# Block-diagonal input products in a recurrent layer, and the mixture of experts dealt over 64 steps

**Profile.** The page is one execution under the profiler, slowest core; times in us unless marked ns, Lnnn a source line. Parts: engine busy times, 40 slices in busy tenths (PEclk is TensorE's granted clock), DMA queues, the critical chain, the costliest instruction groups (busy, mean ns, idle before and its releaser), DMA issues.

```text
span 9564.8 us, 322815 instructions
## 1 busy us (share of the span) xinstructions
PE 8391.7 (88%) x119232; PEld 5548.5 (58%) x119232; DVE 6636.1 (69%) x30559; ACT 5174.0 (54%) x15379; POOL 3064.2 (32%) x3899
## 2 busy tenths in 40 slices
PE   7888888888887469999999999899999999999998
PEld 4555554555554136666666666666666666666665
DVE  6777776777776666666666666776767777676776
ACT  6777776777776334444444444444444444444444
POOL 4555554555554000000000000333434344343434
PEclk9999999999999655555555555666666666666665
DMA  0000000000001320000000000000000000000000
GB/s 22 12 12 12 12 12 14 19 20 20 19 20 29 102 59 10 11 11 10 11 11 10 10 11 12 23 21 21 22 22 22 21 21 22 22 22 21 21 21 20
DMA packets 593826, 195.54 MB, mean 20 GB/s; under 512 B 425152, under 2 KB 593008, under 8 KB 593280
## 3 DMA queue, kind: packets, MB, share of 16 engines
q1 hardware_dynamic: 593408, 189.11, 8.0%
HBM read 98.30 MB, written 90.57 MB: 20 GB/s over the span
## 4 chain that ended last, share of the span: by engine, by line
PE 46%; DVE 11%; ACT 3%; issue 2%; DMA 0%; DVEq 0%; SPq 0%; POOL 0%; POOLq 0%
PE g_G L1022 33%; PE m_Y L1090 4%; DVE g_pre_n L1294 4%; PE m_U L1090 4%; PE m_A L1090 4%; ACT g_rz L1187 3%; DVE g_zh L1300 2%; PE m_W L1090 1%; DVE g_zh L1303 1%; PE m_B L1090 1%; DVE g_zn L1305 1%; DVE g_zn L1308 1%; DVE g_zh L1301 1%; DVE m_cs L1366 1%; DVE g_zn L1306 0%
## 5 line engine op out<-in xcount | busy, mean ns | idle before, releaser
L1187 ACT ACTIVATE g_rz<-g_G 128x32 f32<-128x32 f32 x3168 | 632.4, 200 | 3232.6 <-PE g_G L1022 3230.0
L1022 PE MATMUL g_G<-g_zh,g_wz 128*128 128x16 f16 (+1 forms) x28503 | 1517.5, 181 | 381.1 <-DVE g_zh L1300 294.6
L1294 DVE TENSOR_TENSOR_SCAN g_pre_n<-g_rz,g_G 128x32 f32<-128x32 f32 x3168 | 699.0, 221 | 1622.9 <-ACT g_rz L1187 1573.7
L1022 PEld LDWEIGHTS g_G<-g_zh,g_wz 128*128 128x128 f16 x28503 | 1155.0, 105 | 1085.5 <-DVE g_zh L1300 766.0
L1022 PE MATMUL g_G<-g_zn,g_wh 128*128 128x16 f16 (+1 forms) x28503 | 1564.0, 180 | 113.0 <-DVE g_zn L1308 58.0
L1022 PE MATMUL g_G<-g_x,g_wi 128*64 128x64 f16 x14256 | 1424.3, 267 | 0.0
L1022 PEld LDWEIGHTS g_G<-g_x,g_wi 128*64 128x64 f16 x14256 | 1095.1, 157 | 489.0 <-issue 435.1
L1022 PEld LDWEIGHTS g_G<-g_zn,g_wh 128*128 128x128 f16 x28503 | 1167.5, 104 | 265.8 <-DVE g_zn L1308 92.4
L484 POOL TENSOR_TENSOR s<-s,mx 128x784 f32<-128x784 f32 x512 | 865.7, 1691 | 947.2 <-DVE mx L568 918.6
L1432 POOL TENSOR_TENSOR m_dif<-m_fw,m_rv 128x128 f32<-128x128 f32 x198 | 90.9, 459 | 3088.5 <-DMA m_rv<-hist 3088.5
L1189 ACT ACTIVATE g_omz<-g_rz,g_half_s 128x16 f32<-128x16 f32 x3168 | 975.0, 308 | 103.2
(11 more groups left out here) (219 smaller groups left out, 14631.5 us busy)
## 6 DMA issues: line engine op xcount, KB each, us to landing
hist<-g_h SPq DMA_DIRECT2D x396, 64.0 KB, 2.0
g_x<-x_hi SPq DMA_DIRECT2D x792, 16.0 KB, 1.7
g_x<-x_lo SPq DMA_DIRECT2D x792, 16.0 KB, 1.7
m_res<-resid SPq DMA_DIRECT2D x198, 64.0 KB, 1.8
m_rv<-hist SPq DMA_DIRECT2D x396, 32.0 KB, 2.0
m_fw<-hist SPq DMA_DIRECT2D x396, 32.0 KB, 2.0
out<-m_y SPq DMA_DIRECT2D x198, 64.0 KB, 1.6
tok<-xo SPq DMA_DIRECT2D x64, 196.0 KB, 2.0
```

The source lines that it names most:

```text
L1022: return nc.tensor.matmul(dst, a, b, start=start, stop=True, skip_group_check=True)
L1187: A(rz[:, :, :, 1], RZ[u][:, :, j, :], ACT.Tanh, scale=0.5 * unscale).then_inc(rz_ready, 1)
L1294: V.tensor_tensor_scan(pre_n[:].rearrange("p b e -> p (b e)"), rz[:, 0].rearrange("p b e -> p (b e)"), NX[u][:, j].rearrange("p b e -> p ( ...
```

**Old kernel.**

| | before |
|---|---|
| median of three runs | 9527.81 us |
| profiled execution | 9566.61 us, span 9564.8 us |
| mean granted clock of TensorE | 0.719 of full speed |
| PE / DVE / ACT / POOL busy | 88% / 69% / 54% / 32% of the span |
| PE, in the chain that ended last | 46% of the span (state and input products 33%) |

**Reference program.**

```python
h = tok_ref(x, ...)                                  # (16, 3136, 64)
h = concatenate([h, txt], axis=1)                    # (16, 3168, 64)
h = h + attn_ref(layernorm(h), ...)                  # the GRU layer
h = h + ffn_ref(layernorm(h), ...)                   # the mixture

# attn_ref, for each direction; the reverse one runs over xn[:, ::-1]
def step(h, xt):                                     # xt = x @ w_ih.T + b_ih
    gh = h @ w_hh.T + b_hh
    r = sigmoid(xt[:, :H] + gh[:, :H])
    z = sigmoid(xt[:, H:2*H] + gh[:, H:2*H])
    n = tanh(xt[:, 2*H:] + r * gh[:, 2*H:])
    h_new = (1 - z) * n + z * h
g = sigmoid(concatenate([fwd, rev], -1) @ gate_w.T + gate_b)
out = (g * fwd + (1 - g) * rev) @ out_w.T + out_b + residual

# ffn_ref: logits of 8 experts, softmax, the two best, renormalised
for e in range(8):
    out = out + combine[:, e:e+1] * (gelu(t @ w1[e] + b1[e]) @ w2[e] + b2[e])
```

**Modification.** In the preparation ScalarE writes a second copy of the two fp16 parts, with each block of 8 tokens reversed, and it is stored too. The reverse direction's input is read from that copy into partitions 64 to 127, the forward one's into 0 to 63, and the input weights are arranged in a block-diagonal way: 9 products of 128 columns per 8 steps replace 36 of 64. One bias product (64 rows by 512 columns) replaces two of 128 rows.

In the mixture the operations sit at new steps, from 4 to 63, where they were at 3 to 52: an expert pair's up products and the spreading of its shares stand at one step, the down products three steps later. The reciprocal root's two rounds are at two steps. The up products stay in fp32; the product of the second bias is two fp16 products, for one in fp32. The sum `base` moves from GpSimd to VectorE, and `ct` is no longer kept.

```diff
-AT_GATE, AT_GATED, AT_MIX, AT_SUM, AT_CENTER, AT_SQUARE, AT_MEAN = 3, 6, 7, 8, 8, 10, 11
-AT_VAR, AT_GUESS, AT_RSTD, AT_BASE, AT_ROUTE, AT_KEEP, AT_RANK, AT_CHOOSE = 13, 14, 14, 21, 22, 24, 26, 28
-AT_SHARE, AT_COMB, AT_TURN, AT_CT, AT_SPLIT, AT_B2 = 30, 30, 31, 32, 32, 37
-AT_UP = (33, 37, 41, 45)
-SPREAD, GELU, WEIGH, DOWN = 1, 2, (2, 4), 5
-AT_OUT = 52
+AT_GATE, AT_GATED, AT_MIX, AT_SUM, AT_CENTER, AT_SQUARE, AT_KEEP_CENTERED, AT_MEAN = 4, 6, 9, 10, 12, 14, 15, 17
+AT_DIFFER, AT_VAR, AT_GUESS, AT_NEWTON, AT_RESCALE, AT_NEWTON_2, AT_NORM = 5, 18, 19, 19, 23, 24, 26
+AT_ROUTE, AT_KEEP, AT_RANK, AT_CHOOSE, AT_BASE, AT_SHARE, AT_COMB = 29, 30, 30, 34, 38, 39, 39
+AT_TURN, AT_CT, AT_SPLIT, AT_B2 = 40, 42, 43, 48
+AT_UP = (47, 51, 55, 59)
+WEIGH, DOWN = (1, 2), 3
+AT_OUT = 63
...
+            def turn(n, u, nt):
...
+                for t, src in ((xat[u], xa[u]), (xbt[u], xb[u])):
+                    blocks = lambda x: x[:, 0:HB * nt].rearrange("p (n t b) -> p n t b", t=T8, b=HB)
+                    last = A(blocks(t), blocks(src)[:, :, ::-1, :], ACT.Copy)
+                last.then_inc(turned, 1)
...
-        PROJ = [(g, d, hf, w, p) for g in range(3) for d in (0, 1) for hf in (0, 1)
-                for w, p in ((wi1, 0), (wi2, 0), (wi1, 1))]
+        PROJ = [(g, w, p) for g in range(3) for w, p in ((wi1, 0), (wi2, 0), (wi1, 1))]
+
+        PROJ_AT = [range(0), range(0, 1), range(1, 2), range(2, 3), range(3, 4), range(4, 5), range(5, 7), range(7, 9)]
...
-            def set_biases(u, i):
-                mm(G[u][:], ident_s[:], flat((bias1, bias2)[i][:]), start=i == 0)
+            def set_biases(u):
+                mm(G[u][:], bias_w[:], bias_at[:], start=True)
 
             def project(u, i):
-                g, d, hf, w, p = PROJ[i]
-                dst = (RZ[u][:, g] if g < 2 else NX[u][:, :, :, 1])[C * d:C * d + C, :, HB * hf:HB * hf + HB]
-                src = x[:, u, d, p]
-                return mm(dst, w[:, hf, d, g, :], src[:, ::-1, :] if d else src)
+                g, w, p = PROJ[i]
+                dst = RZ[u][:, g] if g < 2 else NX[u][:, :, :, 1]
+                return mm(dst.rearrange("p t (a b) -> p a t b", a=2), w[:, g].rearrange("p d c -> p (d c)"), x[:, u, p])
...
-                if more and j < 2:
-                    set_biases(1 - u, j)
-                if more and j == 2:
+                if more and j == 0:
+                    set_biases(1 - u)
+                if more and j == 1:
                     pe.wait_ge(x_loaded[1 - u], (i + 1 + u) * 64)
-                if more and j >= 2:
-                    n = len(PROJ) // (T - 2)
-                    for q in range(n * (j - 2), n * (j - 1)):
+                if more:
+                    for q in PROJ_AT[j]:
                         m = project(1 - u, q)
...
-                    mm(Y[:, 0:TW], bw[:], ct[:], stop=False)
+                    mm(Y[:, 0:TW], bw1[:], cs[parity(AT_B2, odd)][:], stop=False)
+                    mm(Y[:, 0:TW], bw2[:], cs[parity(AT_B2, odd)][:], start=False, stop=False)
...
+                    V.scalar_tensor_tensor(base[par][:], xn[par][:], 1.0 / HSCALE, h2[par][:], ALU.mult, ALU.add).then_inc(on["based"], 1)
...
-                    P.tensor_tensor(base[par][:], h2[:], xn[par][:], ALU.add).then_inc(on["based"], 1)
```

More of the change, by code:

```diff
@@ L639 @@
 NBLK = S // T8
+LATER = {}
 def prepare(nc, consts, tok, txt, xparts, resid):
+    turned_parts = [nc.dram_tensor(k, (128, HB * S), F16, kind="Internal").ap() for k in ("x_hi_turned", "x_lo_turned")]
+    LATER.update(turned_parts=turned_parts)
     Q = 4
@@ L658, in prepare @@
         x, sq, l1, l2, r1, r2, xs, res = (each(k) for k in ("x", "sq", "l1", "l2", "r1", "r2", "xs", "res"))
-        xa, xb = each("xa", F16), each("xb", F16)
+        xa, xb, xat, xbt = (each(k, F16) for k in ("xa", "xb", "xat", "xbt"))
         G = [ctx.enter_context(nc.psum_tensor(f"b_G{u}", [128, 512], F32)) for u in range(Q)]
@@ L696, in store, with store_turned @@
                     sp.dma_start(dst[:, at], t[:, 0:HB * nt]).then_inc(stored[u], 16)
+            def store_turned(tile, u, nt):
+                sp.wait_ge(turned, tile + 1)
+                at = bass.ds(tile * ROW, HB * nt)
+                for dst, t in ((turned_parts[0], xat[u]), (turned_parts[1], xbt[u])):
+                    sp.dma_start(dst[:, at], t[:, 0:HB * nt]).then_inc(stored[u], 16)
             for u in range(Q):
@@ L745, in body @@
                     A(r2[u][:, 0:w], l2[u][:, 0:w], ACT.Exp, scale=-0.5).then_inc(rstd, 1)
-            tiles(act, body)
+            body(0, range(Q), GRID)
+            with nc.Fori(0, GRID // Q - 1, engines=[act.engine], hint_back_edge=True) as n:
+                body(n + 1, range(Q), GRID)
+            last = GRID // Q
+            for u in range(Q):
+                turn(last - 1, u, GRID)
+            body(last, (0,), NTXT)
+            turn(last, 0, NTXT)
         @block.vector
@@ L872, in recur @@
         TW = 2 * IT * HB
-        ct, cs = mb("ct", [2 * NE, TW]), mb("cs", [48, TW], F16)
+        cs = [mb(f"cs{u}", [48, TW], F16) for u in (0, 1)]
         hg, hm = ([mb(f"{k}{a}", [128, TW]) for a in (0, 1)] for k in ("hg", "hm"))
@@ L907, in due, with parity, at_most @@
             return n if not isinstance(n, int) or 0 <= n < TILES else None
+        def parity(at, odd):
+            return (odd + FIRST + at // IT) % 2
+        def at_most(n):
+            return min(n, TILES) if isinstance(n, int) else n
         def iterations(eng, body):
@@ L1052, in _ @@
             pe.wait_ge(x_loaded[0], 64)
-            for i in (0, 1):
-                set_biases(0, i)
+            set_biases(0)
             for i in range(len(PROJ)):
@@ L1109, in mixture @@
                     pe.wait_ge(on["summed"], n + 1)
-                    if not (isinstance(n, int) and n == 0):
-                        pe.wait_ge(on["logits_kept"], n)
-                    mm(B_[:, 0:TW], center[:], h2[:]).then_inc(on["centered"], 1)
+                    if not (isinstance(n, int) and n < 2):
+                        pe.wait_ge(on["comb_split"], n - 1)
+                    mm(B_[:, 0:TW], center[:], h2[parity(AT_CENTER, odd)][:]).then_inc(on["centered"], 1)
                 n = due(i, AT_MEAN, j)
@@ L1115, in mixture @@
                     pe.wait_ge(on["squared"], n + 1)
+                    if not (isinstance(n, int) and n == 0):
+                        pe.wait_ge(on["logits_kept"], n)
                     mm(A_[:, 0:TW], mean[:], sq[:]).then_inc(on["var_ready"], 1)
[L1117 to L1126, removed]
+                n = due(i, AT_ROUTE, j)
+                if n is not None:
+                    pe.wait_ge(on["normed"], n + 1)
+                    pe.wait_ge(on["summed"], at_most(n + 2))
+                    for c in (0, 1):
+                        last = mm(A_[:, TW + 2 * NE * c:TW + 2 * NE * c + 2 * NE], xn[parity(AT_ROUTE, odd)][:, 128 * c:128 * c + 128], rw[:])
+                    last.then_inc(on["routed"], 1)
                 for p in range(NP):
@@ L1132, in mixture @@
                         for a in (0, 1):
-                            last = mm(U[a][:, 0:TW], w_up[half[a], p].rearrange("p e c -> p (e c)"),
-                                      xn[(odd + FIRST + AT_UP[p] // IT) % 2][half[a], :])
+                            last = mm(U[a][:, 0:TW], w_up[half[a], p].rearrange("p e c -> p (e c)"), xn[par][half[a], :])
                         last.then_inc(on["up_done"], 1)
[L1136 to L1139, removed]
                         if p or not (isinstance(n, int) and n == 0):
@@ L1142, in mixture @@
                         for a in (0, 1):
-                            last = mm(W[:, TW * a:TW * a + TW], sel16[:, p, a, :], cs[:])
+                            last = mm(W[:, TW * a:TW * a + TW], sel16[:, p, a, :], cs[par][:])
                         last.then_inc(on["spread"], 1)
@@ L1193, in mixture @@
             def mixture(i, odd, j):
-                n = due(i, AT_VAR + 1, j)
+                n = due(i, AT_VAR, j)
                 if n is not None:
                     act.wait_ge(on["var_ready"], n + 1)
-                    A(vs[0][:], A_[:, 0:TW], ACT.Identity, scale=FIRST_NEWTON[0], bias=newton[:, 0:1])
-                    A(vs[1][:], A_[:, 0:TW], ACT.Identity, scale=NEWTON[0], bias=newton[:, 1:2]).then_inc(on["var_scaled"], 1)
+                    if not (isinstance(n, int) and n == 0):
+                        act.wait_ge(on["guessed"], n)
+                    A(var[:], A_[:, 0:TW], ACT.Identity, bias=eps[:]).then_inc(on["var_kept"], 1)
+                n = due(i, AT_NEWTON, j)
+                if n is not None:
+                    act.wait_ge(on["var_kept"], n + 1)
+                    if not (isinstance(n, int) and n == 0):
+                        act.wait_ge(on["newton"], n * 8)
+                    A(vs[0][:], var[:], ACT.Copy, scale=FIRST_NEWTON[0]).then_inc(on["var_scaled"], 1)
+                n = due(i, AT_RESCALE, j)
+                if n is not None:
```

(118 more changed lines are left out.)

78 lines of the change are left out of this document (45 added, 33 removed).

**Predicted.** It took the dependent chain to bound the recurrence alone and TensorE's queue to bound steps beside the mixture; 9528 - 365 (mixture) - 20 + 30 (preparation) gave about 9170 us; predicted 9180 us, range 8930 to 9480.

**Effect.** New time over old: 0.9602, so faster.

The changed kernel takes 9155.68 us, the median of four runs (9154.05 to 9164.2), against 9526.43 us before: a ratio of 0.9602 (95% interval 0.9574 to 0.9631). The profiled executions differ by more, 9564.8 to 9154.5 us of span, because that of before lay 40 us above its median.

What follows compares the result with a forecast made beforehand.

Steps and rivals of the forecast that it cites:

- the input products: Beside the mixture: a quarter as many, each of twice the columns, cost at most half of 6.8 us; 3.4 us a tile saved.
- The new deal puts one TensorE item into each step; I add nothing for it: Mixture beside the recurrence: its operations at new steps, one TensorE item per step, counted as no gain.
- TensorE's queue sets the step: Beside the mixture: a step takes 2.27 us and the tanh waits 209.2 us for TensorE, so its queue bounds the step.
- the whole sum: Savings per tile beside the mixture: 4.9 us together, kept at 3.7 us for hidden parts and VectorE's added sum; 99 tiles, 365 us.
- The forecast's way to the other side: Beside the mixture: the granted clock falls from 0.66 toward the lower level, fp32 products take longer, gain eaten, about 9550 us.
- The second bias: In the mixture: its fp32 product costs 1.0 us a tile; two fp16 products cost perhaps half.
- The bias of the gates: Beside the mixture: one of two bias products goes, saving 1.0 us a tile.
- The preparation: Before the recurrence: ScalarE, busy 211 of 400 us, and the stores get extra work; an estimated 30 us lost.
- The recurrence alone: Recurrence without the mixture, 1.55 us a step: fewer input products mostly lengthen TensorE's wait; 0 to 50 us gained, 20 in the sum.
- small VectorE operations: Recurrence alone: the loop from the last state products through tanh and scan was counted with five of them.

**Why the total was right and its terms were not.**

The forecast said 9180 us, all of it gained where the mixture runs beside the recurrence. The measured 9156 us and the place agree: a step there went from 2.269 to 1.990 us, a step of the recurrence alone stayed at 1.55 us. But that the total came so close is luck: two errors nearly cancelled. For a tile of 16 steps the forecast was 3.7 us, mostly from the input products, and (2.269 - 1.990) x 16 = 4.5 us were measured, for the larger half from the new steps of the mixture.

**Main cause.** The larger half of the gain is the new deal of the mixture, that is its operations at their new steps with what came with them, for which the forecast added nothing. With the deal alone, on the old input products, the kernel took 0.968 of the time before; with the new products alone 0.980; with both 0.960. In the changed kernel it is the even spread of TensorE's items that matters: with only three of them moved onto steps that had one already, the kernel took 9379 us (0.9795), so that what the deal adds to the new products was gone. What a pile looks like in the kernel before, in the timeline of TensorE and of the first tanh:

```profile
7050.67 1.23 PE L1090 MATMUL m_U<-m_xn,m_w_up 64*128 64x256 f32 x4
7050.78 0.20 ACT L1187 ACTIVATE g_rz<-g_G 128x32 f32<-128x32 f32 x1 [1.39 <-PE g_G L1022]
...
7051.83 1.22 PE L1090 MATMUL m_Y<-m_ct,m_bw 16*128 16x256 f32 x2
...
7052.97 0.85 PE L1022 MATMUL g_G<-g_x,g_wi 128*64 128x64 f16 x6
...
7054.44 0.20 ACT L1187 ACTIVATE g_rz<-g_G 128x32 f32<-128x32 f32 x1 [2.60 <-PE g_G L1022]
```

An up product, the product of the second bias and six input products stand between two tanh, and the step takes 3.66 us. Averaged over 6600 to 8000 us, this step and the next took 3.12 and 3.09 us, while others near by took 1.54 to 1.70 us, where the chain through ScalarE and VectorE sets the end and TensorE's room goes unused. With the deal alone no step is over 2.76 us in the same averages. The step of the forecast that failed is "The new deal puts one TensorE item into each step; I add nothing for it": it had said itself that TensorE's queue sets the step, and then counted that queue as a sum over the tile, where it has to be compared with the chain step by step.

**The input products were sized too high.** 4.4 us a tile was forecast for them and the bias, before the whole sum was cut from 4.9 to 3.7 us. Alone they saved (2.269 - 2.119) x 16 = 2.4 us, and on top of the deal (2.048 - 1.990) x 16 = 0.9 us. The profiled execution of the kernel before lay 40 us above its median, so a saving against it may be up to 0.4 us a tile too large. One reason is in their own rows: a quarter as many, but each busy 0.28 us instead of 0.094 us, three times and not twice. Another is probably the clock.

**The clock was named, it fell, and it probably took part of the gain.** The forecast's way to the other side was that emptier queues lower the granted clock, so that each product of the mixture takes longer and the gain is eaten. The clock went from 0.66 to 0.54 with the change, to 0.55 with the new products alone and up to 0.73 with the deal alone. The next table adds the groups of 7000 to 8000 us, per tile of 16 steps; groups overlap, so they are busy time and not time on the path.

| kernel | ratio | step, us | clock | mixture's products busy, us/tile | input and bias products, us/tile |
|---|---|---|---|---|---|
| before | 1 | 2.269 | 0.66 | 17.6 | 8.8 |
| new products alone | 0.980 | 2.119 | 0.55 | 19.3 | 6.2 |
| new deal alone | 0.968 | 2.048 | 0.73 | 15.6 | 8.2 |
| the change | 0.960 | 1.990 | 0.54 | 19.4 | 6.3 |
| the change, each input product twice | 0.962 | 2.005 | 0.68 | 17.0 | 7.8 |
| the change, GpSimd's reciprocal root moved | 0.961 | 2.013 | 0.60 | 18.5 | 5.9 |

From the deal alone to the whole change the input side got 1.9 us a tile less busy and the mixture's products 3.8 us busier, at a lower clock. The row with doubled products shows how little the removed columns were worth by then: with every input product issued twice, the clock was 0.68 and the time 0.962 of that before. The Trainium skill, "TensorE: Matmul & The Clock Gate", in its part on the clock gate, says that the throttled state is the default and that activity releases it; the trace agrees in direction, 0.54 to 0.68 with the products doubled. The gain was not eaten all the same. From the deal alone to the whole change busy time grew by 1.9 us a tile on balance and the tile became 0.9 us shorter, so part of the longer products must lie beside other work or in steps with room; that is worked out from these sums and no run shows it.

Nor did the clock follow TensorE's own work alone. With only GpSimd's work on the reciprocal root moved, TensorE's instructions and their order unchanged, it rose from 0.54 to 0.60 and the mixture's products were 0.9 us a tile less busy, yet the kernel was not faster (0.961). No run changed the clock alone, so its price is not shown.

**Smaller terms.** The second bias went from 1.0 us a tile to 7.2 us in 12.6 tiles (400/31.8), 0.6 us, about the half that was forecast. The bias of the gates went from 21.9/11 = 2.0 us a tile to 14.8/12.6 = 1.2: 0.8 us saved where 1.0 was forecast. The preparation lost 14.8 us and not 30. The recurrence alone, for which the sum took 20 us, gained 4 us in the first 1584 steps, and the end of the mixture behind the last step, which the forecast left out, took 11.2 us more. The loop has six small VectorE operations from the scan to the last state part where the forecast counted five; no term of its sum goes by that number.

**GpSimd is not the reason.** In steps where GpSimd is busy for over 2 us, the scan and the seven VectorE operations behind it take 2.0 to 2.7 us in sum instead of 1.40 us. The deal also moved those steps, so it could have hidden that loss behind TensorE. It mattered little: with GpSimd's work on the reciprocal root moved to steps where TensorE has little to do, the ratio was 0.9611 and a tile took 0.4 us more. The eight operations sum to 26.95 us a tile before and 26.67 us after, so the loss was not removed either.

What stays open: how much of the deal's gain comes from the old piles being gone, since they were read from the timeline and not undone one by one in the kernel before; why the clock rose when only GpSimd's work moved; and whether the product of the second bias in fp16, the sum moved to VectorE and the second buffers, which the deal also brought, have a share of their own. Those three were in every kernel with the new steps and were not undone alone.

**What to carry to other kernels.**

When one engine's queue interleaves a dependent loop with independent work, compare the work with the loop's slack step by step: an item in a step with room is nearly free, a second item in one step costs most of its length. Here three items moved onto steps that had one cost 0.42, 0.68 and 1.05 us, with 0.57, 0.87 and 1.20 us busy, and the steps that they left became only 0.15 us shorter together. A change that thins TensorE's work should be priced at the clock that is granted afterwards, so look at what else runs on TensorE in that stretch. A right total is no proof of its terms: only the kernels with one part alone showed which part paid.

**What the hardware showed that was not expected.**

Beside the mixture TensorE's mean granted clock lay between 0.51 and 0.73 in these kernels. It rose with what was issued between the mixture's products, and work could then be added at almost no cost: 18 more products of 128 columns a tile raised it from 0.54 to 0.68 and lengthened the tile by 0.24 us. It also rose, to 0.60, when only GpSimd's operations were moved; what did that is not shown.

VectorE's operations are stretched one by one by GpSimd. From the timeline of the changed kernel, GpSimd first, then VectorE:

```profile
7618.40 0.73 POOL L1485 TENSOR_TENSOR m_beat<-m_beat,m_low 128x256 f32<-128x256 f32 x1 [3.88 <-DVE m_beat L1426]
7619.21 0.80 POOL L1488 TENSOR_TENSOR m_lead<-m_beat 128x256 f32<-128x256 f32 x1
```

```profile
7618.36 0.22 DVE L1352 TENSOR_TENSOR_SCAN g_pre_n<-g_rz,g_G 128x32 f32<-128x32 f32 x1
7618.50 0.67 DVE L1358 SCALAR_TENSOR_TENSOR g_zh<-g_rz,g_h 128x16 f16<-128x16 f32 x1
7619.09 0.16 DVE L1359 SCALAR_TENSOR_TENSOR g_zh<-g_rz,g_h 128x16 f32<-128x16 f32 x1
7619.28 0.76 DVE L1361 TENSOR_TENSOR g_zh<-g_zh 128x16 f16<-128x16 f32 x1
```

The operation at 7619.28 took 0.76 us, until GpSimd's 0.80 us operation was done; in the recurrence alone, 4000 to 4400 us, it takes 0.175 us. The scan, one of whose inputs lies in PSUM, kept its 0.22 us. The Trainium skill, "SBUF — State Buffer", section "Who interferes with whom", says that a VectorE operation with both inputs in SBUF contends with a GpSimd operation that reads SBUF; the trace agrees in these rows, where the one ended at 7620.04 us and the other at 7620.01.
